# A graph attention layer on one core: another order for TensorE's scores, row scores and weighted sums

**Profiler page.** One profiled execution on the slowest core, in us unless ns is written; L12 is line 12 of the kernel. 1 busy time (PEld: TensorE's weight loads), 2 busy tenths in 40 slices (PEclk: granted clock), 3 DMA queues, 4 the chain that ended last, 5 costly groups with the idle time before them and its releaser, 6 DMA issues.

```text
span 5028.6 us, 96097 instructions
## 1 busy us (share of the span) xinstructions
PE 4745.6 (94%) x37776; PEld 2110.2 (42%) x37776; DVE 3155.3 (63%) x10272; ACT 4281.7 (85%) x4689; POOL 906.7 (18%) x734
## 2 busy tenths in 40 slices
PE   5999999999999999999999999999999999999997
PEld 1344444444444444444444444444444444444443
DVE  4666666666566666666666666666666666666660
ACT  0788888888888898888888888888888888898888
POOL 4021112111211111111211121112111221111110
PEclk9999999999999999999999999999999999999999
DMA  5233323252323423323333252323432234222310
GB/s 127 57 96 85 85 55 87 70 112 55 81 68 89 86 68 73 83 70 86 83 72 75 63 114 55 83 64 78 100 81 57 72 93 94 62 71 68 81 31 3
DMA packets 162094, 381.56 MB, mean 76 GB/s; under 512 B 90392, under 2 KB 133400, under 8 KB 137640
## 3 DMA queue, kind: packets, MB, share of 16 engines
q1 hardware_dynamic: 161640, 375.40, 31.6%
HBM read 350.19 MB, written 25.15 MB: 75 GB/s over the span
## 4 chain that ended last, share of the span: by engine, by line
PE 74%; ACT 19%; issue 5%; DVE 1%; DMA 1%; SPq 1%; POOL 0%; POOLq 0%; DVEq 0%; ACTq 0%
PE sums_ps L652 22%; PE tile L636 20%; ACT tile L407 19%; PE tile L625 17%; PE row L606 12%; PE row L585 1%; DVE unread L470 1%; PE row L592 1%; PE row L663 1%; PE row L577 0%; DMA x_prep<-in_x 0%; DMA adj_in<-in_adj 0%; SPq L228 0%; PE row L615 0%; DMA q_sb<-qk_parts 0%
## 5 line engine op out<-in xcount | busy, mean ns | idle before, releaser
L470 DVE CUSTOM_DVE_ANT_0 unread<-row,pen 125x500 bf16<-125x500 f32 x4608 | 2868.5, 676 | 1408.5 <-PE row L606 1381.3
L407 ACT ACTIVATE tile<-tile 125x1000 f32<-125x1000 f32 x2304 | 2171.7, 986 | 725.3 <-PE tile L625 725.1
L415 ACT ACTIVATE probs<-tile 125x1000 f32<-125x1000 f32 x2304 | 2198.5, 1018 | 4.9 <-PE tile L636 4.8
L636 PE MATMUL tile<-diag,pen 128*128 128x125 bf16 x18432 | 1440.5, 220 | 207.8 <-ACT tile L407 151.2
L606 PE MATMUL row<-k_sb,q_sb 128*128 128x500 bf16 x4608 | 1489.4, 378 | 34.7 <-DVE block_max L470 17.7
L636 PEld LDWEIGHTS tile<-diag,pen 128*128 128x128 bf16 x18432 | 1047.9, 98 | 1059.0 <-ACT tile L407 996.6
L625 PE MATMUL tile<-q_sb,k_sb 128*128 128x500 bf16 x4608 | 1332.5, 376 | 0.3 <-ACT probs L415 0.3
L652 PE MATMUL sums_ps<-probs,v_sb 125*32 125x500 f32 x9216 | 1206.5, 596 | 0.2 <-ACT probs L415 0.2
L625 PEld LDWEIGHTS tile<-q_sb,k_sb 128*128 128x128 bf16 x4608 | 362.7, 97 | 1114.5 <-ACT probs L415 844.3
L340 POOL TENSOR_SCALAR pen<-adj_in 125x3000 bf16<-125x3000 f32 x192 | 516.6, 2691 | 1618.1 <-PE tile L636 1424.4
L606 PEld LDWEIGHTS row<-k_sb,q_sb 128*128 128x128 bf16 x4608 | 451.3, 98 | 449.7 <-DVE block_max L470 62.7
(11 more groups left out here) (42 smaller groups left out, 671.7 us busy)
## 6 DMA issues: line engine op xcount, KB each, us to landing
adj_in<-in_adj SPq DMA_DIRECT2D x192, 1312.5 KB
adj_in<-in_adj SPq DMA_DIRECT2D x192, 152.3 KB
k_sb<-qk_parts SPq DMA_DIRECT2D x256, 93.8 KB, 5.3
qk_parts<-parts SPq DMA_DIRECT2D x144, 125.0 KB
q_sb<-qk_parts SPq DMA_DIRECT2D x96, 187.5 KB, 3.3
x_prep<-in_x SPq DMA_DIRECT2D x48, 125.0 KB
q_sb<-qk_parts SPq DMA_DIRECT2D x48, 125.0 KB, 3.5
x_in<-in_x SPq DMA_DIRECT2D x48, 125.0 KB
```

Of the source, the lines that this page charges most:

```text
L407: act.activation(tile_ps[t % 2][0:ROWS, :, 0:SPAN], tile_ps[t % 2][0:ROWS, :, 0:SPAN], ACT.Prelu, scale=1.0 / SLOPE, alpha=SLOPE).then_inc ...
L415: act.activation(probs[0:ROWS, quad % 2, 2 * half:2 * half + 2, :], tile_ps[t % 2][0:ROWS, :, 0:SPAN], ACT.Exp, scale=SLOPE / ATT ** 0.5). ...
L470: dve.tensor_tensor_reduce(out=unread[:, n % RING, :], in0=row_ps[n % RING][0:ROWS, 0:SPAN], in1=pen[0:ROWS, chunk % 2, r, g * SPAN:(g + 1 ...
L636: last = pe.matmul(tile_ps[half][:, e, r * ROWS:(r + 1) * ROWS], pen[:, chunk % 2, r, t * ROWS:t * ROWS + WIDE], diag[:, chunk % 2, r, 2 * ...
```

**Timings so far.**

| What | Value |
|---|---|
| time, median of 3 runs | 5029.08 us |
| profiled execution: its time, its span | 5030.39 us, 5028.6 us |
| TensorE matmul busy | 4745.6 us, 94% of the span |
| ScalarE busy | 4281.7 us, 85% |
| VectorE busy | 3155.3 us, 63% |
| GpSimd busy | 906.7 us, 18% |
| mean granted TensorE clock | 0.998 |

**Task.**

```python
# x: 8 x 3000 x 64, adj: 8 x 3000 x 3000 of zeros and ones; 4 heads, OUT = ATT = 16
feats   = einsum('bnf,hfo->bhno', h, kernel)
f_self  = einsum('bnf,hfd->hbnd', h, attention_kernel)
f_other = einsum('bnf,hfd->hbdn', h, attention_kernel_2)
scores  = einsum('hbnd,hbdm->hbnm', f_self, f_other)
masked  = a * scores
masked  = where(masked >= 0, masked, 0.2 * masked) / sqrt(16)
masked  = masked + where(a == 0, -1e9, 0)
attn    = softmax(masked, axis=-1) * where(a == 0, 0, 1)
y       = relu(einsum('bhnm,bhmo->bhno', attn, feats) + bias)
out     = layernorm(x + y)          # eps 1e-5, over the 64 features
```

**Patch.** The weighted sum of a tile is done in two halves of 250 columns: the first between the scores of half 1 and the mask of half 0, the second behind the mask of half 1. Two row scores now stand between the two scores, and the others between the two masks. The 96 row scores of the next chunk are spread over 23 tiles instead of 21. The maxima are turned in the last tile of a chunk instead of the last but one. The three kinds of preparation for the next graph move from the last three tiles to earlier ones. The shift goes straight from `shift_parts` to `diag` in three DMAs, without DRAM.

```diff
-NEXT_ROWS = (0,) + (5, 4) * 9 + (5, 5, 5) + (0,) * 2
+NEXT_ROWS = (2,) + (4, 4, 4, 5) * 5 + (4, 5) + (0,)
...
+        VISITS = {"X": (2, 10), "Q": (5, 13), "V": (7, 17)}
...
                 sp.wait_ge(shift_step, (chunk + 1) * SHIFT_STEPS)
-                sp.dma_start(shift_dram[a, :, :].rearrange("k (g p) -> g k p", p=ROWS), shift_parts[:, a, :, :]
-                             ).then_inc(shift_stored, 16)
-                sp.wait_ge(shift_stored, (chunk + 1) * 16)
                 if chunk >= 2:
                     sp.wait_ge(tile_masked, (chunk - 1) * TILES * 2)
-                sp.dma_start(diag[ROWS:128, a, :, :, :].rearrange("k r h p -> k (r h p)"), shift_dram[a, :, :]
-                             ).then_inc(shift_loaded[a], 16)
+                for k in range(3):
+                    sp.dma_start(diag[ROWS + k:ROWS + k + 1, a, :, :, :].rearrange("k r h p -> k (r h) p"),
+                                 shift_parts[:, a, k, :]).then_inc(shift_loaded[a], 16)
...
-            def weigh(chunk, t):
+            HALF = SPAN // 2
+
+            def weigh(chunk, t, half):
...
                 pe.wait_ge(tile_exp, 2 * quad + 2)
+                cols = slice(half * HALF, (half + 1) * HALF)
                 for h in range(HEADS):
-                    last = pe.matmul(sums_ps[VW * h:VW * h + VW, 0:SPAN], v_sb[:, b % 2, h, t, :],
-                                     probs[0:ROWS, quad % 2, h, :], start=(t == 0), stop=(t == TILES - 1),
-                                     tile_position=(0, VW * h))
-                last.then_inc(weighted, 1)
+                    last = pe.matmul(sums_ps[VW * h:VW * h + VW, cols], v_sb[:, b % 2, h, t, :],
+                                     probs[0:ROWS, quad % 2, h, cols], start=(t == 0 and half == 0),
+                                     stop=(t == TILES - 1), tile_position=(0, VW * h), skip_group_check=True)
+                if half == 1:
+                    last.then_inc(weighted, 1)
...
+                    before = (chunk, t - 1) if t > 0 else (chunk - 1, TILES - 1)
                     tile_score(chunk, t, 0)
-                    for i in rows[0:1]:
+                    for i in rows[0:2] if t > 0 else []:
                         row_score(chunk + 1, i)
+                    if t == TILES - 1 and chunk + 1 < ALL_CHUNKS:
+                        turn_maxima(chunk + 1)
                     tile_score(chunk, t, 1)
-                    for i in rows[1:3]:
-                        row_score(chunk + 1, i)
+                    if before[0] >= 0:
+                        weigh(*before, 0)
                     tile_mask(chunk, t, 0)
-                    for i in rows[3:]:
+                    for i in rows[2:] if t > 0 else rows:
                         row_score(chunk + 1, i)
                     tile_mask(chunk, t, 1)
-                    if t > 0:
-                        weigh(chunk, t - 1)
-                    elif chunk > 0:
-                        weigh(chunk - 1, TILES - 1)
+                    if before[0] >= 0:
+                        weigh(*before, 1)
...
-                    if t == TILES - 2 and chunk + 1 < ALL_CHUNKS:
-                        turn_maxima(chunk + 1)
-                    for step in steps_in(chunk):
-                        if t == TILES - 3:
+                    for n, step in enumerate(steps_in(chunk)):
+                        if t == VISITS["X"][n]:
                             visit_nodes(*step)
...
```

**Predicted.** The loop through ScalarE was to shrink to about 3.7 us, leaving TensorE's own order as the bound; 205 us gained in the tiles, less 30 to 70 us net at the seams, gave 4880 us, range 4770 to 4985.

**Outcome.** Change in run time: +5.2%.

The changed kernel takes 5293.01 us (median of 4 runs, 5292.68 to 5295.59), the kernel before 5029.02 us in the same comparison: a ratio of 1.0525 with a 95% interval of 1.051 to 1.054. It became slower by 264 us.

A forecast was written before the change was run, and what follows sets the result against it.

The forecast's parts named there:

- its sum for the seams: At the chunk seams: maxima turn, query load and copy of the sums, 1.5 us x 48, net 30 to 70 us lost.
- The tile: Within a chunk, away from the seams: 3.9 us for a tile with four row scores, 4.1 with five, from 4.11.
- The gain: Over the tiles of a chunk: 94.3 instead of 98.6 us, 4.3 us x 48 = 205 us saved.
- The wait for the query load: At the seam, row scores begin one tile earlier, behind a load landing in 3.3 us: up to 1 us.
- The shift waits: At the mask, waiting for the shift through two DMAs: 36 us in all, which largely go.
- The way to the other side: Each half sum 0.8 us instead of 0.56, seams 2 us: four-row tile 4.3, whole about 5200 us; slower 0.12.
- The turn of the maxima: In the last tile of a chunk, after five rows: about 0.5 us of wait.

**Why the prediction was wrong.**

The main cause of the 264 us: two stops of TensorE for loads, made by the new places of the row scores and of the preparation. In the changed kernel TensorE waits 150 us for the query load (47 seams, 3.2 us each) and about 100 us for the features of the next graph (21 chunks), and behind each stop of 2.6 us or more it is at half clock until 3 to 6 us after it. With both placed later and the rest of the change kept, the kernel took 4927.03 us instead of 5293.01, at a mean granted clock of 0.999 instead of 0.963. Of those 366 us, 251 are the waits that went, (150.2 - 0.6) + (121.5 - 20.3). The other 115 are mostly the half clock, by an estimate: by the clock records of the traces TensorE worked 285 us at half clock in the changed kernel and 0.5 us with both placed later, and at full clock that work would have taken about half the time, some 140 us less; the other spread of the row scores took some 30 us of that back.

The step of the prediction that failed is its sum for the seams: 1.5 us a chunk, 30 to 70 us net, with nothing in it for the preparation or for the clock. The two new places cost 366 us together.

- **The tile was right.** The prediction said 3.9 us for a tile with four row scores, 4.1 with five, by adding the spacings of TensorE's instructions and 0.2 us for halving the sum. The changed kernel has 3.92 and 4.14, where it had been 4.11 for both. The halves cost 0.56 us each (from 2515.77 to 2516.33, and from 2517.76 to 2518.32) against 0.98 for the whole.
- **The gain was somewhat too large.** It was put at 4.3 us a chunk, 205 us, for all 24 tiles. In the changed kernel the 21 tiles between the second and the last, 15 with four row scores and 6 with five, gain 15 x 0.19 - 6 x 0.03, which is 2.7 us a chunk or some 130 us; the first two hold the stop and the last one the turn of the maxima. The order within the tile alone, put into the kernel before, gave 114 us: there 12 tiles of a chunk have five rows, and such a tile gains nothing. A chunk clear of preparation went from 99.2 to 96.9 us, and the ones with preparation gained about as much.
- **The wait for the query load was seen and mis-sized.** The prediction said up to 1 us, from the landing time of 3.3 us alone. But the load is issued behind the three DMAs of the shift, 1.8 us of issuing, which themselves wait for the turn of the maxima, now a tile later; its three parts then take 1.55 us to issue. From the transpose of the maxima to the issue of the load it is 4.0 us, as before (3.9 us), but a tile later, while the row scores that need the load come a tile earlier. The wait measured 2.5 to 4.7 us, 3.2 on average.
- **The preparation was not in the sum at all.** The prediction reads the two places where rows and maxima move, and passes over the third, the transposes of the next graph's features moved from tile 21 to tile 2. Their load is issued 12 to 14 us behind the first query load in the 14 chunks that also store parts, behind adjacency loads and those stores, and lands 9 to 11 us after its issue: 5.3 to 7.7 us of wait. In the other 7, without stores, it is issued 3 to 5 us behind, lands 13 to 15 us after its issue, and is waited for less than 2 us, but for the first time (3.2 us). In the kernel before it was as late (3 to 18 us behind, landing in 9 to 15 us), and TensorE, which came to it at tile 21, didn't wait. With the row scores placed later, and so without the query wait, the wait became 10 us (238.5 us in all, less 20, over 21 chunks). With this one load issued ahead of the adjacency loads and stores as well, it landed within 4.7 us of its issue, the wait went, and the time fell from 5190.56 to 4925.79 us.
- **The price of a stop was counted as its length.** A stop of 3.2 us cost 4.8 to 5.2 us a chunk: a chunk without preparation fell from 102.1 to 97.3 us with the row scores alone placed later, and from 102.4 to 97.2 with the preparation already placed later. (The rows are then spread over one tile fewer, which by the tiles' own times costs some 0.6 us, so the stop cost that much more.) In one stretch TensorE was at full clock up to a stop of 3.8 us; then the granted clock was 0.50 for 5.39 us. The Trainium skill says on the page "TensorE: Matmul & The Clock Gate" (Part 1, What's actually happening) that "the default state is throttled, and activity releases the throttle"; this trace agrees, with 1.00 ahead of the stops, 0.50 behind them, and 1.00 again later.
- **The shift waits did not go.** The prediction took back most of the 36 us that the mask waited for the shift, which now goes without DRAM. The same wait, of the weight loads for the mask, was 45.4 us in the changed kernel, where the maxima are turned a tile later.
- **The way to the other side that was named did not happen.** It was a dearer half of the sum, 0.8 us, and seams of 2 us, for 5200 us. The half cost 0.56 us. The seam did cost more than 2 us, by the query load that the prediction had put at up to 1 us. That the measured time lies on this side is luck, not this mechanism. The sum for that way was off too: 0.4 us more for each of 24 tiles and seams of 2 us give, by the prediction's own terms, some 5340 us.
- **The turn of the maxima was about right.** The prediction gave 0.5 us; the transpose waits 0.55 us for the row maxima in the changed kernel.

The rival explanation, that more and denser matmuls lower the clock by themselves, fell: the same 46992 matmuls run at 0.999 when the two stops are gone.

**What to carry to other kernels.**

When work moves earlier in an in-order stream, follow each of its inputs back to the issue of its load, and read there what stands ahead of it in the issuing engine's program: here that made the load late twice, by its issue and by a landing two to four times as long behind the transfers ahead of it. Price a stop of a busy TensorE by its length plus the half clock that may follow it. Where two waits stand one behind the other on the same path, take both away before judging either: placing the row scores later saved 102 us alone, placing the preparation later 126 us, and both together 366 us.

**What the runs showed of the hardware.**

- In the changed kernel a stop of TensorE of 3.8 us was followed by 5.4 us at 1.2 GHz, one of 5.4 us by 4.4 us, while one of 1.5 us had no such trace. The clock was at half behind all 61 of its stops of 2.6 us or more after the first 160 us. A short stop is no safety: with the row scores placed later, one of 1.35 us was followed by 3.4 us at half clock, and with the order within the tile alone one of 2.13 us.
- An issue can hold the issuing queue for long: of six stores of the parts in a row, 125 KB each, four took 0.57 to 0.64 us each and the fifth 5.02 us, 9.09 us in all with the sixth. What held it is not shown. The three small copies of the shift took 1.77 us.
- A load lands later behind other transfers: the 125 KB of `x_prep` took 9.3 to 14.9 us from issue to landing behind adjacency loads and stores, and 3.9 to 4.7 us ahead of them. The Trainium skill says on the page "DMA: Bandwidth & Descriptors" (Queues, rings and completion order) that on each DMA engine descriptors are consumed in ring order; these times agree with it.
- A weighted sum of 500 float32 columns in four column groups held TensorE for 0.98 us, and each half of 250 for 0.56 us, so that the cut itself cost 0.14 us.
